# Moving the layer norm of two tiles of chunk 2 into the end of the first stage of an eight-core RWKV block

## The diff under test

The layer norm up to `xt` of tiles 8 and 9, the first two of chunk 2, is done in steps 13 and 14 of the first stage, that of tiles 10 and 11 at g = 2 and g = 4 of chunk 0's output units (before: tiles 8 to 11 at g = 0, 2, 4, 6). The transposes keep their places. Tiles 12 to 15, chunk 3, are loaded right after the stores of output units 2 to 5 of chunk 0 (before: two after the last reload of a `kr` weight that follows unit 7, then one each at rows 2 and 4). From chunk 4 on nothing moves.

```diff
--- before.py
+++ after.py
@@ -213,6 +213,8 @@
                     if m == NS - 1:
                         for i in range(7):
                             out_store(i)
+                            if 2 <= i < 2 + NT:
+                                x_load(3 * NX + i - 2)
                     if m < NS:
                         continue
                     kind, row, use = RING[m]
@@ -220,9 +222,7 @@
                     if kind == "kr":
                         if row >= 1 or c == 2:
                             out_store(8 * (c - 1) + row - 1)
-                        if c == 2 and row == 0:
-                            x_load(NT * (c + 1))
-                        if c + 1 < NCH and row in (0, 2, 4):
+                        if 3 <= c < NCH - 1 and row in (0, 2, 4):
                             x_load(NT * (c + 1) + row // 2 + 1)
                     else:
                         if row == 1:
@@ -444,8 +444,13 @@
                 ln_ev(7)
                 att_exp(0)
                 for s in range(1, 2 * G):
-                    for i in range(3 * s, 3 * s + 3):
-                        gate(i)
+                    gate(3 * s)
+                    if s >= 2 * G - 3 and s < 2 * G - 1:
+                        ln_rstd(2 * NX + s - 2 * G + 3)
+                    gate(3 * s + 1)
+                    if s >= 2 * G - 3 and s < 2 * G - 1:
+                        ln_xt(2 * NX + s - 2 * G + 3)
+                    gate(3 * s + 2)
                     att_rec(s - 1)
                     att_exp(s)
                 att_rec(2 * G - 1)
@@ -459,11 +464,14 @@
                         l = NT * (c + 2) + g // 2
                         if 1 <= c < NCH - 1 and g >= 1:
                             att_rec(a - 1)
-                        if c + 2 < NCH and g % 2 == 0:
+                        if c == 0 and g in (2, 4):
+                            ln_rstd(l + 1)
+                            ln_xt(l + 1)
+                        if 1 <= c < NCH - 2 and g % 2 == 0:
                             ln_rstd(l)
                         if 1 <= c < NCH - 1:
                             att_exp(a)
-                        if c + 2 < NCH and g % 2 == 0:
+                        if 1 <= c < NCH - 2 and g % 2 == 0:
                             ln_xt(l)
                         if c + 2 < NCH and g % 2 == 1:
                             ln_ev(l)
@@ -580,8 +588,12 @@
                 att_max(0)
                 for s in range(1, 2 * G):
                     att_scan(s - 1)
+                    if s >= 2 * G - 3 and s < 2 * G - 1:
+                        ln_bn(2 * NX + s - 2 * G + 3)
                     ffn_h(3 * s)
                     att_den(s - 1)
+                    if s >= 2 * G - 3 and s < 2 * G - 1:
+                        ln_nb(2 * NX + s - 2 * G + 3)
                     ffn_h(3 * s + 1)
                     ffn_h(3 * s + 2)
                     att_max(s)
@@ -599,7 +611,10 @@
                     for g in range(G):
                         a = G * (c + 1) + g
                         l = NT * (c + 2) + g // 2
-                        if c + 2 < NCH and g % 2 == 0:
+                        if c == 0 and g in (2, 4):
+                            ln_bn(l + 1)
+                            ln_nb(l + 1)
+                        if 1 <= c < NCH - 2 and g % 2 == 0:
                             ln_bn(l)
                         if 1 <= c < NCH - 1:
                             att_max(a)
```

## The program it belongs to

```python
xn = _layernorm(x, axis=-1)                      # no gain, no bias
k = einsum('btc,hc->bth', xn, Wk); r = einsum('btc,hc->bth', xn, Wr); v = r
y = wkv_scan(-exp(time_decay), time_first, k, v) # recurrence along the tokens, per channel
attn = einsum('bth,ch->btc', sigmoid(r) * y, Wo)
h = silu(xn @ wg.T) * (xn @ wu.T)                # hidden 3072, int weights / 127
x = x + attn + einsum('bsh,dh->bsd', h, wd)
```

## The kernel as it stood

| | |
|---|---|
| time, median of 3 (lowest to highest) | 1384.52 us (1383.97 to 1384.66) |
| profiled execution, its own time | 1385.48 us |
| its span, slowest core; range over the cores | 1383.9 us; 1377.6 to 1383.9 us |
| TensorE busy | 1351.5 us (98%) |
| VectorE, ScalarE, GpSimd busy | 50%, 30%, 3% |
| TensorE's share of the chain that ended last | 96% |
| TensorE idle, by releaser | 26.1 us for `xt` (6 times), 3.0 us for `xn` |
| the same after 60 us | 10.2 us for `xt` (2 times) |
| mean granted TensorE clock, by core | 0.995 to 0.998 |

### Profiler output for the unedited kernel

The page is one execution under the profiler, slowest core; times in us unless marked ns, Lnnn a source line. Parts: engine busy times, 40 slices in busy tenths (PEclk is TensorE's granted clock), DMA queues, the critical chain, the costliest instruction groups (busy, mean ns, idle before and its releaser), DMA issues.

```text
span 1383.9 us, 18351 instructions; the slowest of 8 cores (1377.6 to 1383.9 us)
## 1 busy us (share of the span) xinstructions
PE 1351.5 (98%) x6400; PEld 619.0 (45%) x6400; DVE 689.2 (50%) x1125; ACT 409.0 (30%) x687; POOL 35.1 (3%) x70
## 2 busy tenths in 40 slices
PE   4999999898999999999999999999999999999999
PEld 2444444343444444444444444444444444444444
DVE  5566666424871178521784128842388314771110
ACT  5545454211431133311332123321233212221100
POOL 0111111000000000000000000000000000000000
PEclk9999999999999999999999999999999999999999
DMA  9799999923434543445334454344533443325411
GB/s 235 139 187 205 193 172 183 203 76 92 131 98 169 169 137 119 122 152 168 122 116 137 149 169 131 107 138 152 167 108 120 151 155 118 112 92 167 152 43 57
DMA packets 65035, 194.15 MB, mean 140 GB/s; under 512 B 7472, under 2 KB 10544, under 8 KB 64816
## 3 DMA queue, kind: packets, MB, share of 16 engines
q1 hardware_dynamic: 55584, 167.81, 36.9%
q0 software_dynamic: 9360, 25.17, 12.7%
HBM read 184.56 MB, written 33.55 MB: 158 GB/s over the span
## 4 chain that ended last, share of the span: by engine, by line
PE 96%; DMA 1%; ACT 1%; DVE 1%; DVEq 1%; issue 0%; SPq 0%; ACTq 0%
PE ps L307 32%; PE ps L311 32%; PE ps_o L325 24%; PE ps_o L332 8%; PE ps L293 1%; DMA x_buf<-x_tm 1%; ACT xt L379 0%; DVEq L478 0%; DVE bnst L476 0%; DVE SAB L511 0%; DVEq L518 0%; ACT enr L401 0%; ACT ek L399 0%; ACT lnv L370 0%; DVE mv L479 0%
## 5 line engine op out<-in xcount | busy, mean ns | idle before, releaser
L307 PE MATMUL ps<-xn,ring 128*128 128x512 bf16 x2048 | 485.6, 380 | 3.1 <-ACT xn L385 3.0
L311 PE MATMUL ps<-xn,ring 128*128 128x512 bf16 x2048 | 484.7, 380 | 0.0
L537 DVE SCALAR_TENSOR_TENSOR h_act<-ps,silu 128x512 bf16<-128x512 f32 x192 | 132.4, 690 | 442.0 <-PE ps L311 427.6
L325 PE MATMUL ps_o<-wd_bf,h_act 128*128 128x512 bf16 x1536 | 346.9, 383 | 0.0
L307 PEld LDWEIGHTS ps<-xn,ring 128*128 128x128 bf16 x2048 | 200.4, 98 | 245.2 <-issue 5.2
L311 PEld LDWEIGHTS ps<-xn,ring 128*128 128x128 bf16 x2048 | 200.6, 98 | 242.7 <-issue 1.7
L408 ACT ACTIVATE silu<-ps 128x512 f32<-128x512 f32 x192 | 114.6, 597 | 453.3 <-PE ps L307 453.0
L325 PEld LDWEIGHTS ps_o<-wd_bf,h_act 128*128 128x128 bf16 x1536 | 150.6, 99 | 179.3 <-issue 6.5
L332 PE MATMUL ps_o<-wo_bf,outp 128*128 128x512 bf16 x512 | 121.0, 379 | 0.0
L390 ACT ACTIVATE den<-den 128x512 f32<-128x512 f32 x64 | 40.3, 630 | 251.9 <-DVE den L525 251.7
L544 DVE TENSOR_TENSOR xres<-xres,ps_o 128x512 f32<-128x512 f32 x64 | 44.0, 688 | 93.6 <-PE ps_o L332 92.6
(11 more groups left out here) (40 smaller groups left out, 399.2 us busy)
## 6 DMA issues: line engine op xcount, KB each, us to landing
ring<-gu_bfd SPq DMA_DIRECT2D x144, 512.0 KB, 3.5
ring<-kr_bfd SPq DMA_DIRECT2D x48, 512.0 KB, 3.8
xres<-x_tm SPq DMA_DIRECT2D x64, 256.0 KB, 4.2
out_tm<-xres SPq DMA_DIRECT2D x64, 256.0 KB, 4.0
x_buf<-x_tm SPq DMA_DIRECT2D x28, 512.0 KB, 5.1
ring<-w_gu POOLq DMA_DIRECT2D x24, 512.0 KB, 12.0
gu_bfd<-ring SPq DMA_DIRECT2D x24, 512.0 KB, 7.7
ring<-w_kr POOLq DMA_DIRECT2D x8, 512.0 KB, 7.8
```

The source lines that it names most:

```text
L307: ins = te.matmul(bank(kind, idx, 0), w[:, gc * D:(gc + 1) * D], xn[c % 2][:, gc, :], start=(gc == 0), stop=(gc == G - 1))
L311: ins = te.matmul(bank(kind, idx, 1), w[:, C + gc * D:C + (gc + 1) * D], xn[c % 2][:, gc, :], start=(gc == 0), stop=(gc == G - 1))
L325: te.matmul(ps_o[i % 2], h_act[c % 2][:, hg * TC + tt * D:hg * TC + (tt + 1) * D], wd_bf[:, half, hg * 512:(hg + 1) * 512], start=(hg == 0 ...
L537: ve.scalar_tensor_tensor(out=h_act[c % 2][:, hg * TC:(hg + 1) * TC], in0=bank("gu", i, 1), scalar=1.0 / (127.0 * 127.0), in1=silu[i % 3], ...
```

## On the chip

Faster: a run takes 0.95% less time than it did.

The kernel with the change takes 1370.65 us (median of 4, 1370.15 to 1374.02) against 1384.59 us (median of 4, 1383.97 to 1385.05) of the kernel before on the same chip: ratio 0.9905, 95% interval 0.9888 to 0.9922, or 13.9 us less. The forecast was 1368.5 us with a range of 1366.0 to 1373.5 us.

The account below looks back on a forecast made before the run. TensorE was taken to bound the kernel; removing 5.72 + 4.53 us of waiting, 2.41 + 2.54 us of slow matmuls and about 0.4 us for each of two transposes, 16.0 us in all, gave 1368.5 us, range 1366.0 to 1373.5 us.

Parts of the forecast that it names:

- Where the time was: Ahead of the transposes of tiles 8 and 12: TensorE, otherwise busy nearly always, waits 5.72 and 4.53 us for xt.
- The clock's share: Behind each wait, at 1.2 GHz: 24 matmuls lose 2.41 and 2.54 us, each transpose about 0.4 us.
- The added work: First-stage steps of about 14 us: a tile adds about 1.7 us each to VectorE and ScalarE, beside the path.
- the feared spell of TensorE held in steps 13 and 14: Way to a slower kernel: moved layer norm holds TensorE 11.9 us, plus 2.5 us clock spells; 1386.3 us, slower chance 0.02.
- The weights of the second half: Output units come 8 us earlier while weights land until 276 us; up to 3 us allowed, no term in the sum.
- How early: Tile 8 is ready some 25 us before its transpose; chunk 3's tiles are asked for about 45 us earlier.
- The size: Whole kernel: waits, slow matmuls and half-clock transposes removed sum to 16.0 us; faster by over 0.2% with chance 0.95.

## Review

### Why the prediction was right

The change makes the kernel faster because it removes two stalls of TensorE, and the half-speed matmuls that each stall brought behind it. On the slowest core of the kernel before, followed through both kernels, that is 16.2 us of the path: 10.6 us ahead of the two transposes (waits of 5.72 and 4.53 us, and twice 0.17 us in which the matmul before ran out with nothing behind it) and 5.65 us of transposes and matmuls that ran at 1.2 GHz. Each part of the change takes away one of the two: with the layer norm moved alone the kernel took 1377.07 us, with the loads early alone 1379.27 us, against 1385.95 us before on the same chip, and 1370.67 us with both.

- **Where the time was.** The forecast said that TensorE bounds the kernel and stands still at only two places where the change acts: 5.72 us ahead of the transpose of tile 8, whose statistics wait behind the last attention unit on VectorE (they start at 257.30 us, that unit's last step at 256.69 us), and 4.53 us ahead of tile 12, whose load is late. Right, and the two are independent. With only the layer norm moved the second wait stayed on all eight cores (1.52 to 5.28 us); with only the loads early the first stayed (5.71 to 5.73 us).
- **The clock's share.** The forecast counted 2.41 + 2.54 us for the 24 matmuls behind each wait and 0.4 us for each transpose (0.35 us from start to start). Right: with the waits filled by matmuls that compute nothing of use, which makes no transpose earlier, the matmuls behind ran in 5.34 us at a granted clock of 1.00 and the kernel took 4.7 us less, with as much traffic beside them as before. These terms sum to 5.75 us; 0.45 us of the difference is a wait at tile 12 that the filling made longer, the rest isn't taken apart. The Trainium skill, "TensorE: Matmul & The Clock Gate", "HAM oscillation — how this bites in real kernels", tells of the same mechanism, a wait for a transfer that drops the clock so that the work behind starts at half rate. This case's traces agree in the main, with 24 matmuls in 6.25 to 7.91 us behind waits of 2.56 us and more, wholly or partly at 1.2 GHz, against 5.34 us; but behind three of these waits (2.70, 3.57 and 4.03 us, each on another core) the work started at full rate, with eight transposes in 0.61 us, and the clock fell only under the matmuls after them, which took 7.03 us.
- **The added work.** The forecast held that the layer norm costs nothing in the first stage. Right: in the step with a tile in it VectorE and ScalarE are busy 10.8 of 14 us and TensorE has no idle time, so the feared spell of TensorE held in steps 13 and 14 did not come. It put one more pair of table loads of 1.28 us each to a tile, and the trace has just these. The Trainium skill, "ScalarE: Activation LUTs", "What ACT_TABLE_LOAD costs", gives about 1283 ns for the load and 1380 ns of drain, 2.66 us for a switch. The load agrees, the drain doesn't: the load starts 0.02 us after the instruction before it ends (229.96 and 229.98 us), and the silu that follows starts 1.29 us after its load starts, so that a switch costs 1.28 us here.
- **The weights of the second half.** The forecast left up to 3 us for output unit 4 waiting on them, and no term in the sum. There was no such wait on any core: unit 4 started 8.7 us earlier (278.11 against 286.83 us, both on core 4) and found them there. On that core the down weights had landed by about 268 us, and the second half of Wo, wanted at 283.29 us, at 274.4 us: some 9 us to spare each.
- **How early.** The forecast said that tile 8 would be ready some 25 us before its transpose and chunk 3's tiles asked for about 45 us earlier. Tile 8 was ready at 218.85 us for a transpose at 256.49 us, 38 us ahead: I had put its step one too late. The loads begin at 274.5 us against 319.4 us before on core 3, 45 us, and at 277.3 against 320.5 us on core 4, 43 us. Neither entered the sum.
- **The size.** Forecast 16.0 us; measured 13.9 us in one comparison (1384.59 to 1370.65 us) and 15.3 us in another (1385.95 to 1370.67 us). The step that was a little off is that the stalls of one core, the one that lost most, were taken off the median time. On that core they came to 16.2 us, as forecast, but over the eight cores of the same execution to between 10.6 and 16.3 us, 14 us on average, and once the stalls are gone another core is the slowest: one of the two that began their output units last, 1.0 us later than this one had before (249.59 against 248.55 us). So the spans of the profiled pair differ by 15.0 us. The profiled execution of the kernel before had also taken 1385.48 us, 0.9 us above that comparison's median.

What stays open: how the wait at tile 12 is distributed over many executions wasn't measured; that it explains the spread of the kernel before (1384.59 and 1385.95 us in two comparisons, where the kernel after had 1370.65 and 1370.67 us) is argued from the spread over cores, not shown. One execution of the kernel after took 1374.02 us, with one core at 1372.5 us and a mean clock of 0.999; there is no trace of it, so some stall may be left that comes seldom. And no run moved the layer norm of tile 8 alone: in the kernel before only tile 8 of its chunk was waited for, so whether moving tile 9 gives anything isn't known.

### What to carry to other kernels

When TensorE bounds a kernel, look for the few places where it still waits, and price each as the wait plus what the matmuls behind it lose in clock; here 5.7 us of waiting cost 8.0 to 8.7 us, depending on the core. Ask then whose work is late, and put it where the other engines have slack, even at the price of extra table loads, and issue a load at the first point where its buffer is free rather than where the old order had it. Read such a wait on all cores, not on one: here the one that hung on a load varied over the cores from 1.78 to 4.53 us and the one that hung on another engine from 5.71 to 5.72 us, and the slowest core sets the time.

### What the runs showed of the hardware

I had not expected one execution to show both outcomes of a short wait side by side. With only the layer norm moved, the core that waited 1.52 us ran its next 24 matmuls in 5.34 us, while those that waited 2.56 us or more took 6.25 to 7.60 us; in the kernel before, a core that waited 1.78 us lost no clock either. Nor does the loss grow with the wait: behind the longest one at that place, 5.28 us, the matmuls took the shortest of these times, 6.25 us. So a wait has two prices: its own length, and the slow matmuls, 0.9 to 2.6 us here behind the waits that had any. The waits of 1.5 and 1.8 us had only the first.

With the waits filled by matmuls whose results are overwritten, the clock stayed at 2.4 GHz and the kernel took 4.7 us less, though the transposes came no earlier. That is a cheap way to learn how much of a stall's cost is clock.
